# MLP interleaved with the maxima of the next block and the q side of a later one

### What is the reference?

```python
xq = layer_norm(x, qn_w, qn_b)
ctx = layer_norm(context, cn_w, cn_b)
q = (xq @ q_w).reshape(B, N, H, D)
kv = (ctx @ kv_w).reshape(B, M, 2, H, D)
k, v = (kv[:, :, 0], kv[:, :, 1])
attn = jnp.einsum('bnhd,bmhd->bhnm', q, k) * scale
attn = jnp.where(xa_mask[:, None, :, :], neg, attn)
attn = jax.nn.softmax(attn, axis=-1)
out = jnp.einsum('bhnm,bmhd->bnhd', attn, v).reshape(B, N, C)
x = x + out @ proj_w + proj_b
h = layer_norm(x, n2_w, n2_b)
h = jax.nn.gelu(h @ fc1_w + fc1_b, approximate=False) @ fc2_w + fc2_b
return x + h
```

### Which lines change?

There is one phase. The function `block_steps` alternates `attend` (attention of block i, with the projection, second layer norm and transposes of block i-1) and `between` (MLP of block i-1, maxima of block i+1, transposes and q of block i+2, first layer norm of block i+3). All loops over blocks of the compute engines are unrolled. fc1 and fc2 are loaded and split at the start, in the room of x blocks 4 to 7, which are loaded after them. The hidden values have a ring of three tiles of 512 columns instead of all eight for two blocks, and the second product is done hidden chunk by hidden chunk into a bank for each half of the block. q and its transposes use the banks of the values. ScalarE switches its table twice in each block.

```diff
-        def attention_steps(eng, step):
-            step(0, 0, front=True, more=True, ahead=True)
-            step(0, 1, front=True, attend=True, more=True, ahead=True)
-            with eng.Fori(1, BLOCKS // 2 - 1) as m:
-                step(m, 0, front=True, attend=True, project=True, more=True, ahead=True)
-                step(m, 1, front=True, attend=True, project=True, more=True, ahead=True)
...
+        def block_steps(eng, attend, between):
+            between(-1, 1, maxima=True, front=True, norm=True)
+            attend(0, 0)
+            between(0, 0, maxima=True, front=True, norm=True)
+            attend(0, 1, project=True)
+            between(0, 1, maxima=True, front=True, mlp=True, norm=True)
+            for m in range(1, BLOCKS // 2 - 2):
+                attend(m, 0, project=True)
+                between(m, 0, maxima=True, front=True, mlp=True, norm=True)
+                attend(m, 1, project=True)
+                between(m, 1, maxima=True, front=True, mlp=True, norm=True)
...
+            attend(BLOCKS // 2 - 1, 1, project=True)
+            between(BLOCKS // 2 - 1, 1, mlp=True, last=True)
...
+            # ScalarE, between
+                if mlp:
+                    nc.scalar.preload_act_table_set("gelu_and_others")
+                    gelus(u, 0)
...
+                if mlp and maxima:
+                    nc.scalar.preload_act_table_set("natural_log_exp_and_others")
...
+            # TensorE, attend
+                pe.wait_ge(s["max_done"], i + 1)
+                offsets(i, par, 0, 0)
+                if project:
+                    project_half(i - 1, 0)
+                if beyond(i, 1):
+                    pe.wait_ge(s["out_added"], 2 * i - 2)
+                offsets(i, par, 0, 1)
+                scores(i, par, 0)
+                if project:
+                    project_half(i - 1, 1)
+                offsets(i, par, 1, 0)
+                offsets(i, par, 1, 1)
+                scores(i, par, 1)
+                values(i, 0)
+                offsets(i, par, 2, 0)
+                offsets(i, par, 2, 1)
+                scores(i, par, 2)
+                values(i, 1)
+                offsets(i, par, 3, 0)
+                if project:
+                    pe.wait_ge(s["xn_done2"], i)
+                    pe.wait_ge(s["proj_added"], 2 * i)
+                    transposes(0, "2", "x2_psum", MISC)
+                offsets(i, par, 3, 1)
+                scores(i, par, 3)
+                if project:
+                    transposes(1, "2", "x2_psum", MISC)
+                values(i, 2)
+                values(i, 3)
...
+            # TensorE, between (fc1(c) is chunk c of the first product, fc2(c) of the second)
+                fc1(0)
+                if front:
+                    transposes(0, "", "xt_psum", VAL)
+                    transposes(1, "", "xt_psum", VAL)
+                    transpose_mask()
+                units(0)
+                fc1(1)
+                units(2)
+                fc1(2)
+                fc2(0)
+                units(4)
+                fc1(3)
+                fc2(1)
+                if front:
+                    project_q(i + 2, 0)
+                units(6)
+                fc1(4)
+                fc2(2)
+                if front:
+                    project_q(i + 2, 1)
...
```

More of the change, by code:

```diff
@@ L418, in _, with attend @@
-            attention_steps(pool, step)
-            o_low(BLOCKS - 1, 1)
-            split_fc2()
-            for i in range(2):
-                pool.wait_ge(s["xn_done2"], i + 1)
-                add_bias(i, fc2_bias, "xb_done2")
-            with pool.Fori(2, BLOCKS) as i:
-                inv_std(i, "2")
-                pool.wait_ge(s["xn_done2"], i + 1)
-                add_bias(i, fc2_bias, "xb_done2")
+            front_norm(1)
+            def attend(m, par, project=False):
+                i = 2 * m + par
+                if project:
+                    inv_std(i - 1, "2")
+                    pool.wait_ge(s["xn_done2"], i)
+                    add_bias(i - 1, fc2_bias, "xb_done2")
+                scale_denominator(i, 0)
+                if par == 1 and not (isinstance(m, int) and m == BLOCKS // 2 - 1):
+                    build_kmax(m + 1)
+                finish(i, 0)
+                if isinstance(m, int) and m == 0 and par == 0:
+                    split_fc2()
+                if isinstance(m, int) and m == 0 and par == 1:
+                    split_fc1(1)
@@ new lines, in between @@
+            def between(m, par, maxima=False, front=False, mlp=False, norm=False, last=False):
+                i = 2 * m + par
+                start = isinstance(i, int) and i == -1
+                if start:
+                    pool.wait_ge(s["v_done"], 1)
+                    pool.wait_ge(s["ones_ready"], 1)
+                    build_k_att(0)
+                    build_vpad(0)
+                    pool.wait_ge(s["bias_in"], 48)
+                    add_bias(0, proj_bias, "xb_done")
+                    add_bias(1, proj_bias, "xb_done")
+                    split_proj()
+                else:
+                    scale_denominator(i, 1)
+                    finish(i, 1)
+                    if par == 1 and maxima:
+                        build_k_att(m + 1)
+                        build_vpad(m + 1)
+                    o_low(i, 0)
+                    o_low(i, 1)
+                if norm:
+                    front_norm(i + 3)
+                    add_bias(i + 3, proj_bias, "xb_done")
+                if isinstance(i, int) and i == 0:
+                    split_fc1(0)
+                if last:
+                    inv_std(i, "2")
+                    pool.wait_ge(s["xn_done2"], i + 1)
+                    add_bias(i, fc2_bias, "xb_done2")
@@ L429, in _ @@
+            block_steps(pool, attend, between)
         @block.scalar
@@ L587, in _, with attend @@
-            mlp(0, 0)
-            mlp(0, 1)
-            with act.Fori(1, BLOCKS // 2) as m:
-                mlp(m, 0)
-                mlp(m, 1)
+            def attend(m, par, project=False):
+                i = 2 * m + par
+                if not beyond(i, 0):
+                    act.wait_ge(s["half_done"], 2)
+                for pr in range(4):
+                    exp_pair(i, pr)
+                even_numerators(i, 0)
+                exp_pair(i, 4)
+                exp_pair(i, 5)
+                if project:
+                    x2_high(i - 1, 0)
+                reciprocal(i, 0)
+                exp_pair(i, 6)
+                exp_pair(i, 7)
+                if project:
+                    x2_high(i - 1, 1)
+                even_numerators(i, 1)
+                reciprocal(i, 1)
@@ new lines, in between @@
+            def between(m, par, maxima=False, front=False, mlp=False, norm=False, last=False):
+                i = 2 * m + par
+                u = i - 1
+                if mlp:
+                    nc.scalar.preload_act_table_set("gelu_and_others")
+                    gelus(u, 0)
+                if front:
+                    mask_rows(i + 2, par)
+                if mlp:
+                    gelus(u, 1)
+                if front:
+                    xt_high(i + 2, 0)
+                    xt_high(i + 2, 1)
+                if isinstance(i, int) and i == -1:
+                    split_fc1()
+                if mlp:
+                    gelus(u, 2)
+                    gelus(u, 3)
+                if beyond(i, -1):
+                    o_high(i, 0)
+                if front:
+                    q_high(i + 2, par, 0)
+                if mlp:
+                    gelus(u, 4)
+                if beyond(i, -1):
+                    o_high(i, 1)
+                if front:
+                    q_high(i + 2, par, 1)
+                if mlp:
+                    gelus(u, 5)
+                    gelus(u, 6)
+                    gelus(u, 7)
+                if maxima:
+                    act.wait_ge(s["max_psum"], i + 2)
+                    nc.scalar.activation(offs_t[1 - par][MAX_ROW:OFFS, :], MISC[1][MAX_ROW:OFFS, :], ACT.Copy).then_inc(s["max_done"], 1)
+                if isinstance(i, int) and i == -1:
+                    split_fc2()
+                if mlp and maxima:
+                    nc.scalar.preload_act_table_set("natural_log_exp_and_others")
+                if last:
+                    x2_high(i, 0)
+                    x2_high(i, 1)
+                    for c in range(FC):
+                        gelus(i, c)
@@ L593, in _ @@
+            block_steps(act, attend, between)
         @block.vector
@@ new lines, in add_projection, with half_stats, attend @@
+                v.tensor_tensor(x_half(i, k), MISC[k][:], x_half(i, k), ALU.add).then_inc(s["proj_added"], 1)
+            def half_stats(i, k):
+                dve.wait_ge(s["proj_added"], 2 * i + k + 1)
+                tile_stats(i, 2 * k, "2")
+                tile_stats(i, 2 * k + 1, "2")
+            def attend(m, par, project=False):
+                i = 2 * m + par
+                if project:
```

(159 more changed lines are left out.)

849 lines of the change are left out of this document (310 added, 539 removed).

### What did one profiled run look like?

One profiled execution on the slowest core, in us unless ns is written; L12 is line 12 of the kernel. 1 busy time (PEld: TensorE's weight loads), 2 busy tenths in 40 slices (PEclk: granted clock), 3 DMA queues, 4 the chain that ended last, 5 costly groups with the idle time before them and its releaser, 6 DMA issues.

```text
span 476.4 us, 7640 instructions
## 1 busy us (share of the span) xinstructions
PE 426.4 (90%) x2728; PEld 313.7 (66%) x2728; DVE 287.4 (60%) x624; ACT 235.9 (50%) x349; POOL 189.6 (40%) x152
## 2 busy tenths in 40 slices
PE   1698999998999989899889765999999999999997
PEld 0466556455654645555444454899999998989897
DVE  6946445676676757756574877555656464645331
ACT  1331454555756556655566585454545454545440
POOL 3795126645585456854373757120202020202000
PEclk9885986999999999999999999899999999999999
DMA  7730000000000000000000200001010101010101
GB/s 240 262 102 1 0 1 0 3 1 1 1 0 0 0 0 0 1 1 2 0 1 0 89 0 1 1 2 44 1 45 0 44 0 44 1 44 0 44 24 65
DMA packets 6822, 12.74 MB, mean 27 GB/s; under 512 B 1755, under 2 KB 4367, under 8 KB 6799
## 3 DMA queue, kind: packets, MB, share of 16 engines
q1 hardware_dynamic: 6799, 12.44, 7.5%
HBM read 8.24 MB, written 4.19 MB: 26 GB/s over the span
## 4 chain that ended last, share of the span: by engine, by line
PE 69%; DVE 17%; issue 5%; POOL 3%; ACT 3%; DMA 1%; DVEq 0%; POOLq 0%; ACTq 0%
PE scores L885 12%; PE scores L887 12%; PE scores L886 12%; PE misc L1008 6%; PE scores L974 5%; DVE neg_max L755 5%; PE scores L963 4%; PE even_heads L988 3%; PE misc L1010 2%; DVE arena L852 2%; PE misc L885 2%; PE odd_heads L988 2%; PE misc L886 2%; PE misc L887 2%; PE misc L892 2%
## 5 line engine op out<-in xcount | busy, mean ns | idle before, releaser
L852 DVE TENSOR_TENSOR arena<-probs,arena 128x512 fp32r<-128x512 f32 x64 | 61.0, 965 | 63.4 <-ACT arena L580 63.4
L576 ACT ACTIVATE probs<-scores,fc_bias 128x512 f32<-128x512 f32 x64 | 44.2, 691 | 92.6 <-PE scores L887 88.8
L755 DVE TENSOR_REDUCE neg_max<-misc 128x4 f32<-128x312 f32 x128 | 57.6, 476 | 50.5 <-PE misc L1010 49.7
L476 ACT ACTIVATE probs<-scores 78x1024 f32<-78x1024 f32 x64 | 61.8, 1016 | 49.5 <-PE scores L974 49.5
L885 PE MATMUL scores<-fc_hi,arena 128*128 128x256 f32 x256 | 71.9, 281 | 0.0
L887 PE MATMUL scores<-fc_hi,arena 128*128 128x256 f32 x256 | 71.6, 280 | 0.0
L886 PE MATMUL scores<-fc_lo,arena 128*128 128x256 f32 x256 | 71.4, 279 | 0.0
L885 PE MATMUL scores<-xt_hi,fc_hi 128*128 128x512 f32 x128 | 51.9, 405 | 9.4 <-DVE xt_lo L652 5.6
L1008 PE MATMUL misc<-arena 128*128 128x312 f32 x128 | 49.3, 389 | 11.6 <-DVE neg_max L755 11.2
L1008 PEld LDWEIGHTS misc<-arena 128*128 128x128 f32 x128 | 24.9, 194 | 48.5 <-DVE neg_max L755 26.0
L886 PE MATMUL scores<-xt_lo,fc_hi 128*128 128x512 f32 x128 | 51.1, 399 | 0.0
(11 more groups left out here) (134 smaller groups left out, 835.5 us busy)
## 6 DMA issues: line engine op xcount, KB each, us to landing
x_all<-x SPq DMA_DIRECT2D x8, 512.0 KB, 4.5
out<-x_all SPq DMA_DIRECT2D x7, 512.0 KB, 2.6
fc_raw<-fc_w SPq DMA_DIRECT2D x2, 1024.0 KB, 8.1
probs<-kv_w SPq DMA_DIRECT2D x1, 512.0 KB, 5.9
out<-x_all SPq DMA_DIRECT2D x4, 128.0 KB, 1.9
o_full<-ctx SPq DMA_DIRECT2D x1, 308.0 KB
mask_u<-mask SPq DMA_DIRECT2D x1, 308.0 KB, 6.9
q_raw<-q_w SPq DMA_DIRECT2D x1, 256.0 KB, 6.2
```

The costliest lines, as they stand in the source:

```text
L476: nc.scalar.activation(probs[0:MK, g % 2, 2 * (pr % 2):2 * (pr % 2) + 2, :], ST[pr % 2][0:MK, :, :], ACT.Exp, scale=SCALE).then_inc(s["exp ...
L576: nc.scalar.activation(g_full[c % 2], hidden(u, c), ACT.Gelu, bias=fc1_bias[:, c:c + 1]).then_inc(s["g_full_done"], 1)
L755: v.tensor_reduce(neg_max[:, tt, MAX_ROW + 4 * g:MAX_ROW + 4 * g + 4], MISC[u % 2][:, 0:4 * MK].rearrange("p (h k) -> p h k", k=MK), AX.X, ...
L852: v.tensor_tensor(g_lo(par)[:, c, :], g_full[c % 2], g_hi(par)[:, c, :].bitcast(FP32), ALU.subtract).then_inc(s["g_lo_done"], 1)
```

### What were the times without the change?

| | before |
|---|---|
| time, median of 3 (lowest to highest) | 478.4 us (477.75 to 479.29) |
| profiled execution: its own time, and its span | 478.23 us, 476.4 us |
| TensorE matmul busy | 426.4 us (90%) |
| VectorE, ScalarE, GpSimd busy | 287.4, 235.9, 189.6 us |
| chain that ended last | PE 69%, DVE 17%, issue 5% |

### Faster or slower?

Change in run time: +5.6%.

| | before | after |
|---|---|---|
| time, median (lowest to highest) | 478.85 us (477.75 to 479.31), 4 runs | 505.72 us (504.46 to 506.78), 4 runs |
| span of the profiled execution | 476.4 us | 505.0 us |
| TensorE busy | 426.4 us (90%) | 432.1 us (86%) |
| TensorE idle (span less busy) | 50.0 us | 72.9 us |
| mean granted clock of TensorE | 0.968 | 0.943 |

The kernel became slower: the ratio is 1.0564, with a 95% interval of 1.0531 to 1.0596. The forecast was 453 us, with 437 to 472.

The account below looks back on a forecast made before the run. TensorE was taken as the limit, with its waits to be filled; 478 us, less 19 us over six full blocks and 7 us where the phases met, gave 453 us, range 437 to 472.

Parts of the forecast that it names:

- TensorE's work is unchanged and binds the kernel: Whole kernel: TensorE is the limit, and the change removes no matmul.
- A further 7 us were expected where the phases met: Where the two phases met: 7 us less, since weights are ready early and no block waits for the last projection.
- The stages without an MLP: Attention and maxima ahead of the first MLP: the prediction gave no term for them.
- A steady block: Each full block: 53.0 us before, 49.8 after, 3.2 us less; over six full blocks 19 us.
- The mechanism, waits for the maxima filled with other matmuls: Block's MLP part: maxima, q and transposes between its matmuls fill waits on VectorE's reductions; 11.6 us idle before maxima groups.
- Attention with only the projection beside it: Attention of each block: a chain of exponentials, four groups of 3.6 us plus 3.1 us, estimated at 17.3 us.
- The part of a block with the MLP, the maxima and q: Rest of each block: 22.2 us of MLP and some 10 us of other work, 32.5 us with small stalls.
- The two loads of ScalarE's function table in each block: Each block: two table loads of 1.283 us each should stay hidden behind TensorE's other work.
- The way named to a slower kernel: Eight blocks: open loads 2.6 us, attention stalls 3 us longer; 45 us more, about 498 us; slower had chance 0.10.

### Why was the prediction wrong?

The main cause of the measured 505.7 us is the part ahead of the first MLP. The prediction took 478 us, less 19 us for six steady blocks and less 7 us where the two phases had met; it took the start for no worse than before. In the new order the first two blocks' attention and maxima run one after the other with nothing between them, and on GpSimd and TensorE the weights' preparation was put among them. The first MLP starts at 132.1 us, 31 to 35 us later than the old order could have started one (estimates from its trace), and the rest of the kernel is only 2 to 6 us shorter than the same work before. With the preparation of the weights moved out of the way, the kernel took 490.9 us; with the second block's maxima also woven into the first attention and the layer norm work moved, 486.6 us. So 19.1 of the 26.9 us lost came back by ordering alone, with changes ahead of the first MLP; what follows its start took 372.9 us in the kernel after and 370.0 to 373.1 in all the others.

Point by point:

- **TensorE's work is unchanged and binds the kernel.** Right: 2,728 matmuls in both, busy 426.4 and 432.1 us.
- **A further 7 us were expected where the phases met, since the weights are ready early: this step failed.** The weights land early, but are made ready in GpSimd's queue, between steps of attention. Moving one instruction of 4.50 us (fc2's low part) away from in front of the denominators won 6.4 us. Moving the second half of fc1's low part forward, for which TensorE had waited 8.90 us, won 12.0 us, of which the wait and 1.0 us of low clock behind it are shown to be its own. All preparation early won 14.9 us. The old kernel did lose time where its phases met (five waits of 12.0 us together from 267 to 298 us, the longest 5.6 us), but the new one has its own waits at the end, 7.6 us in all (1.56, 0.99, 1.79, 1.32 and 1.98 us around the last two MLPs), so by the waits alone 4.4 us was the most that could be left of the 7.
- **The stages without an MLP were put at nothing; this is the largest miss, 31 to 35 us by the estimates above.** The second block's maxima with the third's q took 34.9 us at a mean granted clock of 0.65. In a steady block the same matmuls hide among those of the MLP.
- **A steady block: 53.0 us before, 49.8 after, six times 3.2 is 19 us. Mis-sized at both ends.** Before: the projections start at 96.92 and 213.15 us, four steps of 29.06 us, where I had read one step of 29.8; the MLP's transposes, at 342.47 and 435.99 us, give 23.38 us a block, so 52.4 in all. After: the projections of third and seventh attention start at 167.84 and 374.61 us, 51.7 us a block. The gain is 0.7 us a block, some 4 us over six. The mechanism, waits for the maxima filled with other matmuls, worked only on those waits: 7.9 us of them in four steps before, none in four steady blocks after. But TensorE's idle time did not fall (10.3 us before, 11.1 after), since 5.0 us of waits for the low part of the hidden values and 4.0 for the exponentials came in their place.
- **Attention with only the projection beside it, 17.3 us.** Right: 17.6 us, from 218.90 to 236.53 us. (The terms given, four groups of 3.6 us and 3.1 us more, add up to 17.5.)
- **The part of a block with the MLP, the maxima and q, 32.5 us.** 1.4 us too low: it is 33.9 us (from 185.00 to 218.90 us). 1.03 us of it is TensorE's wait for the first low part of the hidden values, which stands in VectorE's queue behind a step that waits for GpSimd.
- **The two loads of ScalarE's function table in each block stay hidden.** Right: with Gelu left out and no switch at all the kernel took 505.6 us, against 505.7. The page "ScalarE: Activation LUTs" of the Trainium skill, section "What ACT_TABLE_LOAD costs", puts a switch at 1,283 ns and a drain of about 1,380 ns. This case agrees with the first number (1.28 us) and shows no drain behind a load: Gelu starts at 188.32 us, 0.02 us after the load that began at 187.02, and that load itself started 0.02 us behind the instruction ahead of it.
- **The way named to a slower kernel: both loads open and attention 3 us longer in each of eight blocks, 498 us.** The time was near the truth and the reason was not. Neither loads nor the thin attention cost it; both were measured at what the sum had for them.

What stays open: the last 7 to 8 us against before. In the best of the kernels tried the first MLP starts at 110.35 us, 9 to 13 us later than the old order could have started one (97 to 101 us, estimates from its trace); there the transposes and q of the third block still stand alone for 14.3 us at a clock of 0.64. That they are the cause was not tried by removing them.

### What carries over to other kernels?

When two phases are woven into one, price the fill and the drain as well as the steady block: list which stages have no partner yet, and read their length and clock. Ask of each one-off job (here the weights' low parts) not only when its data are there, but in whose queue it stands and who is behind it; a 4.5 us job before a 1.3 us job that others wait for cost 6.4 us. A steady gain must be taken from distances over several blocks, since one step 0.7 us longer than the mean was as large as the whole true gain.

### What did the runs show of the hardware?

- **GpSimd can hold VectorE for its whole instruction.** A VectorE instruction over 128x4 values, median 0.157 us, took 4.60 us while GpSimd's of 4.57 us ran beside it; with GpSimd's moved into a gap, the longest of the 16 took 0.161 us. Both read two inputs from SBUF. The page "SBUF — State Buffer" of the Trainium skill, section "Who interferes with whom", says that a VectorE instruction with two SBUF inputs contends with a GpSimd instruction that reads SBUF; the trace agrees. In another kernel such an instruction of 0.166 us started under one of GpSimd's and ended with it, after 1.73 us.
- **Behind a pause TensorE runs at the lower of its two levels for a while.** The mean granted clock was 0.66 in the wait of 8.90 us and 0.73 in the 7.9 us behind it, where the first matmuls of 512 columns start 0.43 us apart; without the wait they start 0.23 us apart, at a clock of 1.00. The first block with an MLP took 35.75 us behind the wait and 34.80 without it, so the low clock cost 1.0 us on top of the wait. The same stands behind the wait of 6.01 us: six matmuls of q, which take 1.57 us in a steady block, took 2.93 us there (82.39 to 85.32 us), and from 81 to 86 us the granted clock was 0.50, which is the level of 1.2 GHz and not 2.4. The page "TensorE: Matmul & The Clock Gate" of the Trainium skill, section "What's actually happening", calls the throttled state the default, which activity releases; the low clock in and behind these waits agrees with that.
